# A vision-transformer block on one core: the order of the work on four engines made anew

**Profile.** One profiled execution on the slowest core, in us unless ns is written; L12 is line 12 of the kernel. 1 busy time (PEld: TensorE's weight loads), 2 busy tenths in 40 slices (PEclk: granted clock), 3 DMA queues, 4 the chain that ended last, 5 costly groups with the idle time before them and its releaser, 6 DMA issues.

```text
span 147.8 us, 2694 instructions
## 1 busy us (share of the span) xinstructions
PE 136.5 (92%) x1028; PEld 109.6 (74%) x1028; DVE 72.8 (49%) x147; ACT 56.1 (38%) x115; POOL 46.8 (32%) x126
## 2 busy tenths in 40 slices
PE   7999999999998799998999995999997999999970
PEld 6677777768676694786887683887876888888850
DVE  3211312775965987729840647703987403330141
ACT  3001122715225855546357433555205451525100
POOL 6301103032097305870353206404147505320022
PEclk9999999999999999999999999999999999999999
DMA  4999999000000000000010010010001100110011
GB/s 147 386 395 403 309 430 415 27 0 4 0 0 7 0 2 2 0 13 0 0 40 0 0 35 4 0 35 0 4 0 35 35 0 0 34 40 4 0 35 35
DMA packets 4386, 10.64 MB, mean 72 GB/s; under 512 B 630, under 2 KB 1942, under 8 KB 3862
## 3 DMA queue, kind: packets, MB, share of 16 engines
q1 hardware_dynamic: 4224, 10.43, 18.8%
q10 hardware_dynamic: 150, 0.05, 0.2%
HBM read 9.26 MB, written 1.21 MB: 71 GB/s over the span
## 4 chain that ended last, share of the span: by engine, by line
PE 65%; DVE 15%; POOL 9%; DMA 4%; issue 3%; ACT 2%; SPq 1%; POOLq 0%; ACTq 0%
PE bank_s L555 22%; PE bank_z L585 9%; DVE recip L890 5%; POOL rstd L330 5%; PE bank_w L585 5%; PE bank_z L433 4%; DMA first<-in_first 4%; PE bank_o L433 3%; PE bank_p L450 2%; PE bank_p L451 2%; PE bank_s L480 2%; PE bank_w L433 2%; PE bank_o L528 2%; DVE n L912 2%; PE bank_o L529 2%
## 5 line engine op out<-in xcount | busy, mean ns | idle before, releaser
L555 PE MATMUL bank_s<-hnT,w 128*128 128x256 f32 (+1 forms) x160 | 33.1, 365 | 1.3 <-ACT hnT L768 1.3
L555 PEld LDWEIGHTS bank_s<-hnT,w 128*128 128x128 f32 x160 | 28.5, 190 | 5.3 <-ACT hnT L768 2.0
L585 PE MATMUL bank_z<-w,act 128*128 128x256 f32 x112 | 26.3, 382 | 0.0
L758 ACT ACTIVATE act<-bank_s,columns_sb 128x256 f32<-128x256 f32 (+1 forms) x40 | 16.2, 455 | 19.1 <-PE bank_s L555 18.9
L585 PEld LDWEIGHTS bank_z<-w,act 128*128 128x128 f32 x112 | 20.7, 190 | 3.0 <-issue 0.3
L330 POOL TENSOR_TENSOR rstd<-var,exponents 128x3 f32<-128x3 f32 (+1 forms) x10 | 10.4, 1041 | 33.4 <-DVE var L903 33.3
L768 ACT ACTIVATE hnT<-bank_s,columns_sb 128x128 f32<-128x128 f32 (+1 forms) x20 | 7.9, 447 | 18.8 <-PE bank_s L539 18.8
L348 POOL TENSOR_TENSOR fvar<-fmv,quarter_eps 128x1 f32<-128x1 f32 (+1 forms) x10 | 3.4, 340 | 30.1 <-DVE fmv L932 30.1
L749 ACT ACTIVATE probs<-bank_s 111x888 f32<-111x888 f32 (+1 forms) x11 | 9.2, 886 | 6.7 <-PE bank_s L480 6.7
L720 ACT ACTIVATE signs<-bank_p 111x40 f32<-111x40 f32 (+1 forms) x11 | 2.3, 206 | 24.8 <-PE bank_p L452 24.7
L883 DVE TENSOR_TENSOR probs<-probs,allowed 111x888 f32<-111x888 f32 (+1 forms) x11 | 11.4, 1040 | 0.6 <-ACT probs L749 0.6
(11 more groups left out here) (114 smaller groups left out, 213.3 us busy)
## 6 DMA issues: line engine op xcount, KB each, us to landing
xT<-in_patches SPq DMA_DIRECT2D x9, 288.0 KB, 7.0
q<-in_fc_q SPq DMA_DIRECT2D x2, 1024.0 KB, 12.9
s<-in_fc_scales SPq DMA_DIRECT2D x2, 1024.0 KB, 14.9
out<-fin SPq DMA_DIRECT2D x9, 128.0 KB, 1.7
first<-in_first SPq DMA_DIRECT2D x2, 544.0 KB, 5.8
first<-in_first SPq DMA_DIRECT2D x2, 272.0 KB, 3.0
wvp<-in_wvp SPq DMA_DIRECT2D x1, 296.0 KB, 7.2
wo<-in_wo SPq DMA_DIRECT2D x1, 256.0 KB, 8.1
```

The costliest lines, as they stand in the source:

```text
L555: last = mm(block[:, i], w1[:, e, f * 128:(f + 1) * 128], hnT[p % 2][:, e, 0:n], start=(e == 0), stop=(e == E2 - 1))
L585: last = mm(z_bank(b)[0:w, 0:D], act2[:, f, in_pair(b)], w2[:, f, :], start=(f == 0), stop=(f == FB - 1))
L758: last = act.activation(act2[:, f, 0:pair_width(p)], hidden_block(p, j)[:, i], ACT.Silu, bias=b1_col[:, f:f + 1])
```

**Old kernel.**

| | before |
|---|---|
| median of 3 runs | 150.28 us |
| profiled execution | 149.49 us |
| its span | 147.8 us |
| TensorE matmul busy (PE) | 136.5 us, 92% |
| VectorE busy (DVE) | 72.8 us, 49% |
| ScalarE busy (ACT) | 56.1 us, 38% |
| Pool busy (POOL) | 46.8 us, 32% |
| granted TensorE clock | 1.00 |

**Reference program.**

```python
h = concat([cls, patches(x) @ W.T + b], axis=1) + pos          # 32 x 37 x 256
paths = sigmoid(h @ Wp + bp)                                   # 8 heads, depth 5
agree = pq * pk + (1 - pq) * (1 - pk)                          # every query with every key
attn = softmax(where(later_key, -inf, cumprod(agree, -1).sum(-1) / 5))
h = layernorm(h + (attn @ (h @ Wv)) @ Wo)
g = layernorm(h) * gamma + beta                                # eps in both norms
z = silu(g @ dequant(fc1) + b1) @ dequant(fc2) + b2
h = layernorm(h + (h + 0.5 * z))
```

**Modification.** The lists of steps of TensorE, ScalarE, VectorE and Pool get a new order, all from the third pair of attention tiles on. Pool makes the factor `undo` right behind the power, in one of two columns, rather than at the start of `carry_over`, and its power waits for the normed tile before it; the counts of `carry_step` follow. One warm-up product of TensorE is left out. No other instruction is added or removed.

```diff
-    KEEP_BUSY = 6
+    KEEP_BUSY = 5
...
-        undo = sb("undo", [128, 1])
+        undo = sb("undo", [128, 2])
...
             def norm_powers(b):
                 w = width(b)
                 pool.wait_ge(var3_ready, b + 1)
+                if b > 0:
+                    pool.wait_ge(n2_ready, b)
                 pool.tensor_tensor(rstd3[0:w, :], var3[0:w, :], exponents[0:w, :], ALU.pow).then_inc(rstd3_ready, 1)
+                pool.wait_ge(rstd3_ready, b + 1)
+                if b > 1:
+                    pool.wait_ge(carry_step, 2 * (b - 2) + 1)
+                pool.tensor_tensor(undo[0:w, b % 2:b % 2 + 1], rstd3[0:w, 0:1], rstd3[0:w, 2:3], ALU.mult).then_inc(undo_ready, 1)

             def carry_over(b):
                 w = width(b)
-                pool.wait_ge(rstd3_ready, b + 1)
-                pool.tensor_tensor(undo[0:w, :], rstd3[0:w, 0:1], rstd3[0:w, 2:3], ALU.mult).then_inc(carry_step, 1)
                 pool.wait_ge(n2_ready, b + 1)
-                pool.wait_ge(carry_step, 3 * b + 1)
+                pool.wait_ge(undo_ready, b + 1)
...
Pool's list:
             norm_powers(2)
+            subset_products(8)
             carry_over(2)
-
-            subset_products(8)
+            subset_products(9)
             final_power(0)
             norm_powers(3)
             carry_over(3)
-            subset_products(9)
...
TensorE's list:
             attention_out(0)
-            project(3, 1, at=range(2, 3))
             values_and_signs(6)
-            project(3, 1, at=range(3, 5))
-            values_and_signs(7)
-            attention_out(1)
             score(4)
             score(5)
-            weigh(1)
+            project(3, 1, at=range(2, 3))
+            attention_out(1)
+            values_and_signs(7)
+            project(3, 1, at=range(3, KT))
             turn_normed(0)
             turn_normed(1)
-            project(3, 1, at=range(5, KT))
+            weigh(1)
             hidden_layer(0)
-            attention_out(2)

             turn_phi(6)
             turn_phi(7)
+            attention_out(2)
             first_feed_forward_out()
             values_and_signs(8)
-            sum_first_z()
-            attention_out(3)
-            values_and_signs(9)
             score(6)
             score(7)
+            sum_first_z()
+            values_and_signs(9)
+            attention_out(3)
+            feed_forward_out(1, 0)
             weigh(2)
-            feed_forward_out(1, 0)
             turn_normed(2)
...
             values_and_signs(10)
-            feed_forward_out(2, 1)
             score(8)
             score(9)
             weigh(3)
             turn_normed(4)
+            feed_forward_out(2, 1)
+            attention_out(5)
             feed_forward_out(3, 0)
-            attention_out(5)
-
-            turn_phi(10)
             feed_forward_out(3, 1)
             turn_normed(5)
+            turn_phi(10)
+            attention_out(6)
             hidden_layer(2)
-            attention_out(6)
+
             feed_forward_out(4, 0)
             score(10)
             weigh(4)
+            turn_normed(6)
             feed_forward_out(4, 1)
-            turn_normed(6)
             attention_out(7)
             feed_forward_out(5, 0)
+            weigh(5)
             feed_forward_out(5, 1)
-
             turn_normed(7)
             attention_out(8)
-            weigh(5)
             hidden_layer(3)
+
+            feed_forward_out(6, 0)
             turn_normed(8)
             attention_out(9)
-            feed_forward_out(6, 0)
             feed_forward_out(6, 1)
+            feed_forward_out(7, 0)
             turn_normed(9)
-            feed_forward_out(7, 0)
             feed_forward_out(7, 1)
...
ScalarE's list:
             projected(6)
-            projected(7)
             exponentials(4)
             exponentials(5)
+            projected(7)
             normed_columns(0)
             normed_columns(1)
...
VectorE's list:
             tokens(3, 0)
+
+            keep_allowed(2)
+            keep_allowed(3)
+            normalise(0)
             normalise_ctx(1)
-
-            normalise(0)
-            keep_allowed(2)
             normed(0)
-            keep_allowed(3)
             products(6)
             normalise(1)
+            normed(1)
+            tokens(3, 1)
             products(7)
-            normed(1)
+            keep_allowed(4)
+            keep_allowed(5)
             normalise_ctx(2)
-            normalise_ctx(3)
-            tokens(3, 1)
             second_weights(0)
             second_weights(1)
+
             normalise(2)
-            keep_allowed(4)
+            normalise_ctx(3)
             normed(2)
-            keep_allowed(5)
-
+            products(8)
             sum_up(0)
-            products(8)
+            products(9)
...
             products(10)
+            normalise_ctx(6)
             sum_up(2)
+            normalise(5)
+            normalise_ctx(7)
             final(2)
-            normalise_ctx(6)
-            normalise(5)
             normed(5)
-            normalise_ctx(7)
...
             sum_up(4)
+            normalise(7)
             normalise_ctx(9)
-            normalise(7)
+            normed(7)
             final(4)
-            normed(7)
...
```

More of the change, by code:

```diff
@@ L181, in vit_block @@
         rstd3_ready, n2_ready = sem("rstd3_ready"), sem("n2_ready")
-        carry_step, n2T_psum, hnT_ready = sem("carry_step"), sem("n2T_psum"), sem("hnT_ready")
+        carry_step, undo_ready = sem("carry_step"), sem("undo_ready")
+        n2T_psum, hnT_ready = sem("n2T_psum"), sem("hnT_ready")
         y_psum, act_ready, z_psum = sem("y_psum"), sem("act_ready"), sem("z_psum")
@@ L329, in norm_powers @@
                 pool.wait_ge(var3_ready, b + 1)
+                if b > 0:
+                    pool.wait_ge(n2_ready, b)
                 pool.tensor_tensor(rstd3[0:w, :], var3[0:w, :], exponents[0:w, :], ALU.pow).then_inc(rstd3_ready, 1)
+                pool.wait_ge(rstd3_ready, b + 1)
+                if b > 1:
+                    pool.wait_ge(carry_step, 2 * (b - 2) + 1)
+                pool.tensor_tensor(undo[0:w, b % 2:b % 2 + 1], rstd3[0:w, 0:1], rstd3[0:w, 2:3], ALU.mult).then_inc(undo_ready, 1)
             def carry_over(b):
                 w = width(b)
-                pool.wait_ge(rstd3_ready, b + 1)
-                pool.tensor_tensor(undo[0:w, :], rstd3[0:w, 0:1], rstd3[0:w, 2:3], ALU.mult).then_inc(carry_step, 1)
                 pool.wait_ge(n2_ready, b + 1)
-                pool.wait_ge(carry_step, 3 * b + 1)
+                pool.wait_ge(undo_ready, b + 1)
                 if b > 3:
                     pool.wait_ge(res_ready, b - 3)
-                pool.tensor_scalar(carry[b % 4][0:w, :], n2[b % 2][0:w, :], undo[0:w, 0:1], 1.0, ALU.mult,
+                pool.tensor_scalar(carry[b % 4][0:w, :], n2[b % 2][0:w, :], undo[0:w, b % 2:b % 2 + 1], 1.0, ALU.mult,
                                    ALU.mult).then_inc(carry_step, 1)
-                pool.wait_ge(carry_step, 3 * b + 2)
+                pool.wait_ge(carry_step, 2 * b + 1)
                 pool.tensor_tensor(carry[b % 4][0:w, :], carry[b % 4][0:w, :], b2_quarter[0:w, :], ALU.add).then_inc(carry_step, 1)
@@ L811, in _ @@
             phi_columns(3)
+            act.preload_act_table(ACT.Exp)
             first_parts()
             projected(8)
-            act.preload_act_table(ACT.Exp)
-            projected(9)
             exponentials(6)
             exponentials(7)
+            projected(9)
             normed_columns(2)
@@ L827, in _ @@
             normed_columns(4)
+            normed_columns(5)
             phi_columns(5)
-            normed_columns(5)
             activated(2)
@@ L910, in normed @@
                     dve.wait_ge(n2T_psum, b - 1)
-                    dve.wait_ge(carry_step, 3 * (b - 2) + 2)
+                    dve.wait_ge(carry_step, 2 * (b - 2) + 1)
                 ts(n2[b % 2][0:w, :], bank_o[0:w, 0:D], mv[0:w, 0:1], rstd3[0:w, 1:2], ALU.subtract, ALU.mult).then_inc(n2_ready, 1)
@@ L919, in residual @@
                     dve.wait_ge(z_psum, 2 * b + 2)
-                dve.wait_ge(carry_step, 3 * b + 3)
+                dve.wait_ge(carry_step, 2 * b + 2)
                 if b > 0:
@@ L1007, in _ @@
             normed(3)
-            products(9)
             normalise_ctx(4)
             normalise_ctx(5)
+            sum_up(1)
+            normalise(4)
+            final(1)
+            normed(4)
             keep_allowed(6)
-            sum_up(1)
             keep_allowed(7)
-            final(1)
-            normalise(4)
-            normed(4)
             products(10)
+            normalise_ctx(6)
             sum_up(2)
+            normalise(5)
+            normalise_ctx(7)
             final(2)
-            normalise_ctx(6)
-            normalise(5)
             normed(5)
-            normalise_ctx(7)
+            sum_up(3)
+            normalise(6)
+            final(3)
+            normed(6)
             keep_allowed(8)
-            sum_up(3)
```

(9 more changed lines are left out.)

**Effect.** New time over old: 0.9631, so faster.

The kernel after takes 145.01 us (median of 4 executions, 144.90 to 145.39) beside 150.53 us for the kernel before (4 executions, 149.62 to 151.87). The ratio is 0.9631, interval 0.9555 to 0.9707: faster by 3.7%. The prediction was 146.8 us with a range of 145.5 to 149.0 us, so the sign held and the gain was too small. In later comparisons the kernel before had medians of 150.03 us (23 executions), 150.05 us (7) and 150.06 us (19), so the gain is nearer to 5.0 us than to 5.5 us. Ratios here leave out executions that took over 1.5% longer than the quickest of the same kernel; medians hold all.

A forecast was written before the change was run, and what follows sets the result against it. The prediction took TensorE to bound the kernel, busy for 136.5 of the 147.8 us span. Of 4.9 us of waits 1.4 us would stay, a gain of 3.5 us, giving 146.8 us, range 145.5 to 149.0 us.

The forecast's parts named there:

- four waits: TensorE's mid-kernel waits for normed tile, turned and scaled tile, context tile, and exponentials freeing score banks: 2.4 + 1.3 + 0.7 + 0.5 = 4.9 us.
- only TensorE's idle time can go: TensorE busy 136.5 of the 147.8 us span, its matmuls unchanged but for one warm-up product, so only idle time can shrink.
- The warm-up product that was dropped: At the start: dropping it saves nothing, since TensorE waits for the first loads right behind it.
- products between a norm and its use: Products of last feed-forward, projections or attention stand between a norm and its turn or hidden layer, helping cover the 4.9 us.
- scores sooner: Scores come sooner, so their exponentials are done when the turns ask; the wait for exponentials was 0.5 us.
- masks away from Pool's powers: Masks no longer run during Pool's powers: first power 1.59 us beside a 1.06 us mask, a later one 0.89 us without.
- what stays: 1.4 us: Waits that stay or are new: about 1.0 us ahead of the second attention tile, two of 0.2 us at turns of tiles 4, 5.
- The rival of the prediction: Reciprocals of 1.55 us make TensorE wait at tiles 0, 2, 5, 7: 1.7 us lost, 152.0 us; chance of slower 0.04.

**Why the prediction had the sign and too small a gain.**

The main cause of the measured outcome: TensorE bounds the kernel, and the new order removes 4.2 us of its idle time between 38 and 112 us. The waits there fell from 5.2 us (nine of them) to 1.0 us (three), and the part of the span behind the first loads fell from 140.7 to 136.0 us. The median fell from 150.06 us (49 executions of the kernel before, beside the experiments) to 145.01 us.

The step of the prediction that failed is its sum. It added four waits to 4.9 us, let 1.4 us of them stand, and took the gain of 3.5 us from a median of 150.28 us, to get 146.8 us. The mechanism held, but the terms were too small: behind the first loads 4.7 us went, and the median from which they were taken was 0.8 us above the execution in which the waits had been read.

**Right: only TensorE's idle time can go.** Its busy time is 136.5 us before and 136.4 us after. The warm-up product that was dropped is worth nothing: dropping it in the kernel before gave a ratio of 1.0011 (0.9984 to 1.0039).

**Right in kind: products between a norm and its use, scores sooner, masks away from Pool's powers.** TensorE's waits for the scaled tile (1.3 us) and for the context tile (0.7 us) are gone, those for normed tiles fell from 2.4 to 0.7 us, and of the two waits for exponentials the one at the turn of tile 4, 0.27 us, stayed. With the masks put back alone the kernel took 146.1 us, 1.1 us more: Pool's first power took 1.59 us again rather than 0.88 us, and TensorE waited 0.8 us longer behind it. The Trainium skill, page "SBUF — State Buffer", section "SBUF: two separate sides", says that a VectorE operation with two inputs in SBUF and a GpSimd operation that reads SBUF shut each other out of the port that they share for a whole instruction. The trace agrees: the power that starts inside a mask is prolonged by about what is left of the mask (0.7 us longer, 0.8 us left), and the power of 0.88 us beside a reciprocal that reads PSUM is not prolonged.

**Mis-sized, the idle time: 4.9 us, in truth 5.2 us.** The sum took four rounded totals and left out a wait of 0.24 us at the values and signs of tile 8, in the waits of the kernel before:

```profile
PE bank_p L450 <- ACT phi_k L740: 0.2, 1, 0.2
```

The nine gaps of the timeline add up to 5.18 us.

**Mis-sized, what stays: 1.4 us, in truth 1.0 us.** The largest part, ahead of the second attention tile, was put at 1.0 us and is 0.49 us; the two of 0.2 us at the turns of tiles 4 and 5 came out at 0.27 and 0.20 us.

**Left out: TensorE's busy time fell with the gaps.** Over the five stretches it fell by 0.56 us, from 85.70 to 85.14 us, for the same products (ahead of them, at the start, it rose by 0.4 us). Timeline of TensorE in the kernel before, products of the same shapes with and without a wait ahead of them:

```profile
48.43 0.44 PE L539 MATMUL bank_s<-ident,n 128*128 128x128 f32 x2 [0.74 <-DVE n L912]
...
65.53 0.38 PE L539 MATMUL bank_s<-ident,n 128*128 128x128 f32 x2
...
91.81 7.17 PE L555 MATMUL bank_s<-hnT,w 128*128 128x256 f32 x32 [0.90 <-ACT hnT L768]
...
113.68 7.17 PE L555 MATMUL bank_s<-hnT,w 128*128 128x256 f32 x32
...
129.12 7.07 PE L555 MATMUL bank_s<-hnT,w 128*128 128x256 f32 x32
```

The products behind a wait take 0.06 to 0.10 us longer here, and with six gaps fewer that would be 0.4 to 0.6 us. But the hidden layer at 113.68 us takes 7.17 us with no wait ahead of it, so that the gaps make the whole difference is not shown. By the stretches between hidden layers the length fell by 4.7 us where the idle time fell by 4.2 us. These three corrections turn the predicted 3.5 us into 5.2 - 1.0 + 0.5 = 4.7 us.

**Left out: the base.** The gain was read in one execution of 149.49 us and subtracted from a median of three, 150.28 us. Even 4.7 us would have given 145.6 us that way, 0.6 us above the measured 145.0 us. Executions of the kernel before lie between 148.6 and 151.9 us; those of the kernel after between 144.9 and 145.4 us. Part of the spread is the start: the products behind the second load begin between 6.78 and 7.90 us in the profiled executions, whatever the order. Part of it may be TensorE's clock: 15 of the 49 executions of the kernel before had a granted clock of 0.986 to 0.989, and none of the twenty of the kernel after and of its three closest variants (six warm-up products, the left waits filled, undo as before) was under 0.993. Without those 15 the median before is 149.9 us, so the clock makes up 0.1 us of the 0.3 us between the 5.0 us of the medians and the 4.7 us; where the rest lies, and what lowers the clock, stays open.

**The rival of the prediction was right in kind for two tiles and far off in size.** It feared that reciprocals of 1.55 us between a norm's statistics and its use would make TensorE wait at tiles 0, 2, 5 and 7, for 152.0 us in all. They stand beside Pool's power, in time in which VectorE would wait for it. Moved ahead of the statistics for the four tiles, they cost 1.9 us: 146.9 us. But a division is longer than the power: at tile 0 it ends 0.8 us behind it, and the two waits for normed tiles that are left, 0.49 and 0.20 us, are those for tiles 0 and 5. What a place behind the norms would give there was not tested.

**Not foreseen: the lists are one change.** TensorE's and ScalarE's new lists with the old ones of VectorE and Pool took 154.9 us, VectorE's and Pool's with the old ones of TensorE and ScalarE 152 to 156 us. Each half alone is slower than before; together they gain 5 us. The loss of the first case hangs on one line: moving one division in VectorE's list took it from 154.9 to 150.0 us, level with the kernel before, but no further. Cut by time rather than by engine, the change adds up: the new order up to the second hidden layer alone gave 148.2 us, from there on alone 148.3 us.

**What to carry to other kernels.**

Where one engine is busy for nearly all of the span (92% here), add up its single gaps from the timeline, stretch by stretch, and subtract from the profiled execution's own time, not from a median of others. Expect a little more than the gaps: here 4.7 us went with 4.2 us of them. Follow the lists of all engines together: an order that helps on one engine can lose 3% if the engine that feeds it still works in the old order, so split such a change by time and not by engine when you try parts of it. Put work that needs no answer from Pool between a value's hand-over to Pool and its return, but no mask, beside which the power took 1.59 us rather than 0.88 us, and if possible nothing that lasts longer than the return.

**What the runs showed of the hardware.**

- A wait of 4.21 us lowered TensorE's granted clock, in the kernel with TensorE's and ScalarE's lists new and the others old: 0.79 in the 4.6 us with the wait and 0.65 over the next 7 us, so some 70% of those at the lower of its two levels (1.2 and 2.4 GHz), and 2.5 us were lost beside the wait. With one division of VectorE moved ahead the long wait was gone, and the clock was 1.00 throughout that part of the kernel. The Trainium skill, page "TensorE: Matmul & The Clock Gate", section "What's actually happening", says that the clock is gated by how busy the engine was of late; the rows agree.
- A mask on VectorE holds up Pool's small operations too. The product of the carry, 0.48 us, took 2.15 us beside two masks of 2.07 us together in the kernel after:

```profile
71.19 0.20 POOL L337 TENSOR_TENSOR undo<-rstd 128x1 f32<-128x1 f32 x1
71.79 2.15 POOL L345 TENSOR_SCALAR carry<-n,undo 128x256 f32<-128x256 f32 x1 [0.40 <-DVE n L914]
```

There nobody waits for the carry, so it costs nothing.

- An operation that starts shortly ahead of a mask can be held up as well. With the new order from the second hidden layer on alone, the factor undo started 0.42 us ahead of a mask of 1.06 us, while VectorE made a norm, and ended with the mask: 1.53 us. Beside a norm alone, at 71.19 us in the rows above, it took 0.20 us. Why it did not end ahead of the mask is not shown.
